# Selective scan: the gating of every other head tile as a GpSimd product with one plus tanh from ScalarE

**Trace summary.** How to read it: one execution, slowest core, us unless ns; L and a number is a source line. 1 busy time by engine, 2 the same in 40 slices (tenths; PEclk the granted TensorE clock), 3 DMA queues, 4 the chain that set the end, 5 groups by cost and what they waited for, 6 DMA issues and landing times.

```text
span 669.8 us, 7386 instructions
## 1 busy us (share of the span) xinstructions
PE 477.4 (71%) x1901; PEld 300.1 (45%) x1902; DVE 433.9 (65%) x1001; ACT 326.9 (49%) x676; POOL 333.7 (50%) x262
## 2 busy tenths in 40 slices
PE   5999999761555436787969997664988776886740
PEld 4676666431222212232346764442655544553630
DVE  0479999998999999998257774667455333333020
ACT  1578899873333324444379996540333222222210
POOL 4323333403666428775223330005778888877875
PEclk9999999985555559898879999555999888889885
DMA  6223443558211124453000001466222332332332
GB/s 191 93 65 97 154 137 126 202 126 240 96 55 70 48 109 137 171 194 133 2 0 1 0 1 31 126 163 272 46 42 46 41 45 45 41 44 46 42 31 24
DMA packets 46705, 59.17 MB, mean 88 GB/s; under 512 B 10806, under 2 KB 39276, under 8 KB 45900
## 3 DMA queue, kind: packets, MB, share of 16 engines
q1 hardware_dynamic: 32304, 39.86, 18.5%
q0 software_dynamic: 12944, 17.93, 13.2%
q10 hardware_dynamic: 1420, 0.96, 0.5%
HBM read 38.25 MB, written 20.47 MB: 88 GB/s over the span
## 4 chain that ended last, share of the span: by engine, by line
POOL 26%; PE 24%; issue 21%; DVE 14%; ACT 11%; DMA 2%; ACTq 1%; DVEq 0%; PEldq 0%; PEld 0%; POOLq 0%
POOL out L1812 12%; POOL work L1802 6%; PE psum L383 4%; DVE work L1133 4%; PE psum L253 3%; POOL work L1267 2%; PE psum L574 2%; DVE xs L1719 2%; PE psum L293 2%; PE psum L564 2%; POOL work L1286 2%; PE psum L1843 2%; PE psum L1853 2%; ACT dt L404 2%; DVE psum L1109 2%
## 5 line engine op out<-in xcount | busy, mean ns | idle before, releaser
L1812 POOL DMA_INDIRECT out<-xs,work x64 | 101.0, 1579 | 22.7 <-issue 18.9
L1802 POOL DMA_INDIRECT work<-x_rows,work x64 | 62.2, 972 | 75.2 <-DVE work L1792 57.9
L1891 ACT ACTIVATE xs<-psum,vec 128x512 f32<-128x512 f32 x64 | 44.0, 688 | 111.8 <-PE psum L1843 110.2
L671 POOL TENSOR_SCALAR xs<-work,convw_s,vec 128x272 f32<-128x272 f32 x32 | 39.3, 1236 | 76.4 <-ACT work L596 76.4
L1843 PE MATMUL psum<-work,dt 128*128 128x512 f32 x128 | 68.6, 667 | 0.8 <-ACT work L1884 0.8
L1789 DVE TENSOR_SCALAR_CACHE_REDUCE work<-psum,first 128x272 f32<-128x272 f32 x64 | 31.9, 499 | 55.9 <-PE psum L1782 55.9
L989 ACT ACTIVATE psum<-first,vec 128x544 f32<-128x544 f32 (+1 forms) x28 | 24.9, 889 | 81.5 <-DVE first L1119 81.5
L915 PE MATMUL psum<-work,ident 128*128 128x272 f32 x64 | 34.9, 701 | 41.1 <-POOL work L1281 41.1
L1853 PE MATMUL psum<-dt,xs 128*128 128x128 f32 x512 | 63.8, 281 | 0.1
L1853 PEld LDWEIGHTS psum<-dt,xs 128*128 128x128 f32 x512 | 61.7, 197 | 1.0 <-issue 0.5
L1906 DVE TENSOR_TENSOR xs<-psum,xn 128x512 f32<-128x512 f32 x16 | 11.1, 692 | 61.3 <-DMA out<-xs,work 55.9
(11 more groups left out here) (262 smaller groups left out, 1116.0 us busy)
## 6 DMA issues: line engine op xcount, KB each, us to landing
first<-patches_in SPq DMA_DIRECT2D x16, 432.0 KB, 2.9
dt_tab<-dt SPq DMA_DIRECT2D x16, 255.0 KB, 3.2
dt_tab<-dtx SPq DMA_DIRECT2D x16, 255.0 KB, 3.4
work<-bc_tab SPq DMA_DIRECT2D x8, 510.0 KB, 6.6
dt<-w_in SPq DMA_DIRECT2D x2, 1792.0 KB, 9.1
h_save<-work SPq DMA_DIRECT2D x1, 2176.0 KB, 6.6
work<-bc_head SPq DMA_DIRECT2D x2, 1088.0 KB, 11.5
work<-h_save SPq DMA_DIRECT2D x1, 2176.0 KB, 8.7
```

Source lines behind the costliest of these rows:

```text
L671: nc.gpsimd.tensor_scalar(both(xs, b)[:, h, :], xpad[s][:, h, 0:T], convw_s[:, h * KC:h * KC + 1], vec[:, V_CB + h:V_CB + h + 1], ALU.mult ...
L1802: pool.indirect_dma_start(gath[u % DEPTH][:, j, :], None, x_rows, bass.IndirectOffsetOnAxis(ap=idx[:, i:i + 1], axis=0)).then_inc(gathered ...
L1812: pool.indirect_dma_start(out, bass.IndirectOffsetOnAxis(ap=idx[:, i:i + 1], axis=0), oute[u % 2][:, j, :], None, compute_op=ALU.add).then ...
L1891: nc.scalar.activation(hid[u % 2][:, f, :], bank[f][:, 0:UNIT], ACT.Gelu, bias=vec[:, V_B1 + u // 2 * FT + f:V_B1 + u // 2 * FT + f + 1]). ...
```

**Old kernel.**

| what | before |
|---|---|
| median of 3 runs | 674.25 us (671.28 to 674.25) |
| profiled execution | 671.61 us, span 669.8 us |
| VectorE busy from 190 to 200 us | 9.57 us of 10 |
| ScalarE, GpSimd busy in the same 10 us | 3.55 us, 6.21 us |
| gating (L1125), 544 columns, VectorE | 698 ns |
| gate (L989), 544 columns, SBUF to PSUM, ScalarE | 719 ns |
| a ScalarE pass of 544 columns, SBUF to SBUF (L1426, later stage) | 0.66 us |
| GpSimd output product (L1281), 544 columns | 1240 ns |
| state scan (L1133) in successive tiles, starts | 192.34, 196.47 us |

**Computes.**

```python
def _pscan(a, b):
    s = jnp.exp(jnp.cumsum(jnp.log(jnp.clip(a, 1e-06)), axis=1))
    return s * jnp.cumsum(b / (s + 1e-08), axis=1)
...
dt = jax.nn.softplus(bcd[..., 2 * DS:] @ dt_w.T + dt_b)
A = -jnp.exp(A_log)
dA = jnp.exp(dt[..., None] * A)
dB = dt[..., None] * B_s[:, :, None, :]
h = _pscan(dA, dB * x_[..., None])
y = jnp.sum(h * C_s[:, :, None, :], axis=-1) + D_skip * x_
```

**Modification.** In head tiles of odd k (eight of sixteen), ScalarE writes the tanh to a new SBUF buffer instead of PSUM, waits for it, and adds one in a second pass over the buffer. GpSimd multiplies the source by it, between the source of k + 1 and the output of k - 1. VectorE leaves its gating of these tiles out. In tile 1, ScalarE first waits for earlier transfers that read the memory under the new buffer.

```diff
+        s_gate = m.take(B * NH * HEAD)
...
+        def by_pool(x):
+            return isinstance(x, Head) and x.k % 2 == 1
...
             def gate(x):
                 until(act, "logsum", x.k + 1)
                 until(act, "inp", x.k)
                 apart(act)
+                if by_pool(x):
+                    if x.k == 1:
+                        for i in range(2):
+                            act.wait_ge(bc_kept[i], 16 * B)
+                            act.wait_ge(head_kept[i], 8 * B)
+                    nc.scalar.activation(s_gate, x.body(s_L[x.L]), ACT.Tanh, scale=0.5,
+                                         bias=vec[:, V_LE:V_LE + 1]).then_inc(s_tanh, 1)
+                    act.wait_ge(s_tanh, (x.k + 1) // 2)
+                    nc.scalar.activation(s_gate, s_gate, ACT.Identity, bias=1.0).then_inc(S["gate"], 1)
+                    return
                 nc.scalar.activation(x.body(psG), x.body(s_L[x.L]), ACT.Tanh, scale=0.5,
                                      bias=vec[:, V_LE:V_LE + 1]).then_inc(S["gate"], 1)
...
             for k in range(K_LOOP):
-                gated(X[k])
+                if not by_pool(X[k]):
+                    gated(X[k])
...
+            def gated_head(x):
+                until(pool, "gate", x.k + 1)
+                until(pool, "src", x.k + 1)
+                nc.gpsimd.tensor_tensor(x.flat(s_w[x.w]), x.flat(s_w[x.w]), s_gate, ALU.mult).then_inc(S["inp"], 1)
...
                 if k + 1 < K_FIRST:
                     source(k + 1)
+                if by_pool(X[k]):
+                    gated_head(X[k])
                 if k:
                     output(X[k - 1])
```

More of the change, by code:

```diff
@@ L709, in build_program @@
                                            "htail", "wpad", "ysum", "added", "picked")}
+        s_tanh = sem("scan_tanh")
         rows_in = [sem(f"scan_rows{i}") for i in range(4)]
```

**Forecast.** VectorE looked like the limit, but its next clip was taken to wait for ScalarE's exponential. Odd tiles plus 2.4 us, less 0.6 us in tile 15, gave 1.8 us on 674.25: 676.0 us, 8 times in 10 between 672.5 and 679.5.

**After the run.** Change in run time: +0.7%.

The changed kernel takes 676.62 us (median of 9, 675.09 to 678.20), the kernel before 671.90 us over its nine runs (668.78 to 675.22). The ratio is 1.007, with a 95% interval of 1.0042 to 1.0099: 4.7 us slower, between 2.8 and 6.7 us. The profiled execution has a span of 676.4 us, against 669.8 us. Not all of that difference is the change's: of the 6.6 us, 0.5 us lie ahead of the first clip of the scan and 2.1 us behind the clip of tile 16 (447.6 us to the end of the span, 445.5 us before).

The account below looks back on a forecast made before the run.

Parts of the forecast that it names:

- taking the gating off VectorE brings nothing in steady tiles: Steady head tiles: removing VectorE's 0.70 us gating frees an engine that must wait just as long for ScalarE's exponential.
- the second pass puts 0.35 us on each of seven odd tiles: Odd tiles 1 to 13: the later exponential moves the next clip 0.35 us later, seven times, plus 2.4 us.
- The slower outcome: Seven odd tiles: new pass, tanh wait and 0.26 us ahead of the decay add in full, 0.75 us each; 679 us.
- tile 15 gives back 0.6 us: Tile 15: four small VectorE operations ahead of the gating cover the later decay, so removing the gating saves about 0.6 us.
- GpSimd's product makes no new wait of VectorE: Head tiles: GpSimd's 1.24 us product runs from about 194.0 to 195.3, ahead of the scan needing it at 196.47 or later.
- The likeliest class: Whole kernel: time within 0.5% of before, chance 0.73; slower by over 0.5% had 0.22, faster by over 0.5% 0.05.

**Why the prediction was right on the mechanism and wrong at both ends of the stage.**

The main cause of the 4.7 us (ratio 1.007, 1.0042 to 1.0099) is ScalarE's second pass, the one that adds one to the tanh. It stands ahead of the log tail (ScalarE's small copy of last columns) and of the exponential (the decay), and VectorE's next clip, which opens the next tile and overwrites what the exponential reads, waits for that exponential. The head tiles are the first 16 steps of the scan, and the change acts in the odd ones; a steady one went from 4.13 us to 4.46 us. With that pass alone left out, GpSimd's product kept, the tiles took 4.13 us again and the kernel 0.9979 of the time before (0.9950 to 1.0008); with the pass kept and the product back on VectorE, they took 4.46 us and the kernel 1.0087 (1.0053 to 1.0120). In tile 15, the last head tile, the time rose from 5.18 us to 5.77 us with the product moved and no second pass, to 6.66 us with the second pass and no product on GpSimd, and to 6.46 us with both.

**That taking the gating off VectorE brings nothing in steady tiles: right.** VectorE was busy 9.6 us of 10 there, which reads like a limit. But its 0.70 us of gating ran beside the 0.58 us exponential that its next clip waits for. With the gating left out and nothing added, 0.72 us of idle time took its place, the tile stayed at 4.13 us, and the kernel's time didn't change (0.9985, 0.9960 to 1.0011).

**That the second pass puts 0.35 us on each of seven odd tiles, 2.4 us: right.** It is 0.33 us in six of them; tile 1 has 0.47 us more, where the gate also starts 0.15 us later. Together that is 2.4 us. The price of the two passes was made up of slightly wrong parts: the tanh takes 0.75 us, not 0.66 us, and the log tail starts 0.56 us behind the start of the second pass, not 0.66 us. What counts is the distance from the gate's start to the log tail's, forecast as 1.36 us and measured as 1.34 us. Only a third of a microsecond of 0.66 us shows in the tile, since the exponential used to wait for VectorE's state scan anyway: it started 0.11 us behind that scan's end, and now starts 0.44 us behind it. The slower outcome that the prediction named, 0.75 us in each of seven tiles, didn't come. Its 0.75 us isn't the sum of the parts it lists either: pass, wait and the 0.26 us ahead of the exponential are 0.96 us, or 0.70 us without those 0.26 us, which the tile had before. The Trainium skill, "ScalarE: Activation LUTs", section "What ACT_TABLE_LOAD costs", gives 186 ns plus 0.833 ns per element for an activation with immediate scale and bias, and about 93 ns more for each pointer operand: estimates from it for 544 columns are 0.64 us for the second pass and 0.73 us for the tanh, whose bias is a pointer. The trace has 0.66 and 0.75 us, so it agrees within 0.02 us.

**That tile 15 gives back 0.6 us: wrong, and this is the step that failed.** The reasoning was that small VectorE operations (the count of live states) stand ahead of the gating there and cover the later exponential. It took their start and their lengths as fixed. They aren't, for two reasons:

- The first of them, a reduction, reads the log tails. ScalarE now makes the last one behind its second pass, and VectorE stood idle for 0.57 us ahead of the reduction. With the second pass left out this idle time was 0 and the tile took 5.77 us.
- Two others now run beside GpSimd and are held until its instruction ends: a tensor_scalar of 128x32 took 0.55 us instead of 0.18 us, a scan of 128x32 took 1.08 us instead of 0.22 us, 1.23 us more together. With tile 15 alone put back as it was, they took 0.18 and 0.22 us, and the tile 5.19 us.

Together with 0.03 us on the reduction that is 1.83 us more, against the roughly 0.6 us that the missing gating saves; the tile went from 5.18 to 6.46 us, 1.28 us up where 0.6 us down was forecast. The removal alone does save 0.51 us there, so the saving was real and was overrun.

The Trainium skill, "SBUF — State Buffer", section "Who interferes with whom", says that VectorE and GpSimd share a pair of ports as an exclusive lock: a VectorE instruction with two SBUF inputs waits for the whole GpSimd instruction that started before it, if that one reads SBUF, and so does a copy or tensor_scalar in a two-port mode. The trace agrees: the scan has two SBUF inputs, the held ones end within 0.1 us of the end of GpSimd's product, and VectorE's large scans and its gating, which read one operand from PSUM, last 1.29, 1.26 and 0.70 us beside a GpSimd instruction as without one. Whether the small tensor_scalar ran in a two-port mode no trace shows.

**That GpSimd's product makes no new wait of VectorE: right in steady tiles, wrong in tile 1.** In steady tiles it takes 1.33 us, where 1.24 us were taken, and ends 1.4 us ahead of the scan that reads it. In tile 1 it stands in program order behind the source of tile 2, which waited for a transfer of rows; the state scan waited 1.18 us, and 0.52 us in a second kernel of the same order. With the product ahead of that source the wait fell to 0. Tiles 0 to 2 took 13.79 and 13.75 us in the two traces with the wait, 12.99 us before. How much this adds in the usual execution isn't settled, since tile 0 takes between 3.78 and 5.48 us from one profiled execution to the next.

**The time.** The forecast of 676.0 us and its range of 672.5 to 679.5 us hold the measured 676.62 us. That it came within 0.6 us is luck: the forecast was 1.8 us of slowing on a base of 674.25 us from three runs, and the measured one is 4.7 us on a base of 671.90 us from nine. The slowing was forecast at well under half its size, and the base, which lay 2.35 us above the median of nine, made up for most of that. The 2.4 us of the seven odd tiles and 1.3 us of tile 15 account for 3.7 us, and the interval (2.8 to 6.7 us) holds that. The rest can be the wait behind tile 1's product or the spread of the runs. The likeliest class, within 0.5% at 0.73, was not the one that came: slower by over 0.5% had 0.22. Had tile 15 been read rightly, the sum would have been 3.7 us, 0.55%.

**What to carry to other kernels.**

An engine that is busy 96% of a stage isn't its limit if its work covers a wait that must be served anyway. Before work is taken off it, look at what the instruction behind the removed one waits for, and whether the new work is put on the engine that serves that wait. At the end of a repeated stage, where other operations join, read each of them for what it reads and for what will now run beside it: a duration measured while the neighbour was idle doesn't hold once the neighbour has been given work.

**What the runs showed of the hardware.**

The prediction had not counted on VectorE's small operations being held by GpSimd. In all the traces the ones that were held end within 0.1 us of the end of a GpSimd instruction that had started before them (GpSimd's end second): 227.60 and 227.57, 228.85 and 228.77 in the changed kernel, 227.90 and 227.81 with the second pass kept and the product back on VectorE. A scan of 32 columns that started at 223.49, before GpSimd's product at 223.52, took its 0.22 us in the kernel before. The reduction, 0.69 us, and the memset, 0.06 us, ran beside GpSimd's products and weren't held. So some small operations cost either their own length or the rest of a neighbour's instruction. The most here was 1.10 us more, for a copy of 128x32 that took 1.29 us instead of 0.19 us in tile 0 of one kernel. A shift of 0.3 us against GpSimd was enough for the scan: 0.03 us ahead of GpSimd's start it took 0.22 us, 0.31 us behind it 1.02 us.

GpSimd's product of source and gate takes 1.33 us for 544 columns, its output product with the broadcast rows of C 1.24 us for the same number.
